# A vision transformer tower on eight cores: halves of x, PSUM banks by result, copies moved off VectorE, new orders

### What is the reference?

```
h = concat(cls_tok, patches @ W.T + b + pos_embed)
h = h + attention(layernorm(h))           # 8 heads of 96, bias by relative position
x2 = layernorm(h)                         # input of the mixing block
normed = layernorm(x2) * g1 + b1
score = sigmoid(normed @ Wr + br)         # one per token
routed = the 6 tokens of lowest score of each image
attn = softmax(q k^T / 4) v @ Wo + bo     # 12 heads of 16, on normed
mix  = (normed + score * pooled) @ Wm + bm
h3 = x2 + where(routed, attn, mix)
out = h + h3 + gelu(layernorm(h3)*g2+b2 @ W1 + bf1) @ W2 + bf2
```

### What was edited?

- **x** lies in memory as two contraction halves (three of the six chunks of 128), each with the three groups in turn; SP issues six loads instead of four, and TensorE does tokens(0, 0), (1, 0), (0, 1), (1, 1), (2, 0), (2, 1). The first half of the query/key weights is loaded ahead of the second half of the value weights; its split is done in three chunks.
- **The bias row** is stored from ScalarE's queue right behind copy_rel; the windows are read ahead of the load of w_o; sum_rel and turn_rel come earlier.
- **PSUM banks** are given by result: each step of each group or unit names a bank of its own in a table, and waits for whatever used that bank last.
- **Copies off VectorE.** The repeated 64 columns of n1, nn2 and n3 are copied by ScalarE (`repeat_*`); so are the biased keys (`bias_k2`), the mix half of the values (`copy_m2`) and the scaled weights of pooled (`lay_spread`); GpSimd makes the unrouted flag (`keep_mask`). ln2 on GpSimd computes its two columns in two instructions.
- **Masked contexts.** probs_values2 now gives heads x slots rows; mask_ctx2 multiplies them with a constant (own head or zero), scatter multiplies both channel halves with the turned, widened selection (`turn_sel`, 108 columns) and so adds the copies up and puts them in place, transposed; copy_ctx2 copies, and project2 adds its product to x2 + mix, which add_merged has put into the same bank by an identity matmul. The identity part of the mix is a matmul of its own too. copy_h3 copies the sum to SBUF behind stats_h3.
- **Feed-forward blocks** are 1 group (111 columns and one of padding) and 2 groups (185 and one).
- **No zero products**: no row of zeros beside bv, copy_vm2 becomes bias_v2 on half the columns, both keep_warm calls go.
- **Orders** of all four engines' lists are new. Of the value blocks only (0, 0) and (1, 0) stay ahead of queries_keys; (0, 1), (1, 1), (2, 0), (2, 1) stand between the first scores and contexts. score_row(0) stands ahead of turn_n2(0), project2(2) ahead of ff1(0, 0), and ff1 of block 1 is no longer interleaved with ff2. On VectorE sum_rel now stands ahead of moments1(2) and split_n1(0), where it came behind split_n1(1).

```diff
-        TOK_BANK, N1_BANK = (0, 1, 2), (3, 4, 5)
-        V_PAIR, QK_PAIR = (3, 0, 1), (2, 3, 0, 1, 2, 3)
-        REL_BANK, REL_AT = 5, 400
-        REP_BANK = 6
-        SCORE_BANK = (0, 1, 3, 0, 1, 0)
-        PT_BANK, CTX_BANK = 4, 5
-        WO_BANK = 2
-        X_BANK, Y_BANK, VM_BANK = (6, 1, 4), (7, 0, 5), 3
-
-
...
+        TOK_BANK, N1_BANK = (5, 6, 4), (1, 3, 0)
+        REL_BANK, REP_BANK = 0, 6
+        V_BANK = ((5, 1), (7, 0), (5, 0))
+        QK_PAIR = (1, 0, 2, 1, 1, 2)
+        SCORE_BANK = (5, 6, 3, 4, 7, 4)
+        PT_BANK = (1, 2, 2, 0, 0, 7)
+        CTX_BANK = (6, 1, 3, 7, 5, 0)
+        WO_BANK, N2_BANK, ROW_BANK = (6, 3, 1), (7, 3, 7), (6, 6, 0)
+        QK2_BANK, VM_BANK, K2_BANK = (7, 2, 4), (0, 3, 7), (5, 4, 2)
+        GATHER_BANK, SEL_BANK, S2_BANK = (7, 2, 5), (4, 5, 5), (0, 3, 2)
+        P2_BANK, PV2_BANK, SCAT_BANK = (4, 4, 2), (3, 3, 7), (6, 0, 4)
+        MIX_BANK, H3_BANK, N3_BANK = (1, 1, 1), (7, 2, 7), (1, 6, 2)
...
+        BLOCK_COLS = (slice(0, AT[1]), slice(AT[1], LIVE))
+        N3_COLS = (slice(0, AT[1] + 1), slice(AT[1] + 1, LIVE + 2))
+        BLOCK_GROUPS = (1, 3)
...
-            at = [PC * n for n in AT] + [PC * LIVE]
-            mid = at[0] + PC // 2 * ROWS[0]
-            sp.dma_start(x_t[:, at[0]:mid], a["x_t"][:, at[0]:mid]).then_inc(ld_x[0], 16)
-            sp.dma_start(x_t[:, mid:at[1]], a["x_t"][:, mid:at[1]]).then_inc(ld_x0b, 16)
-            for g in range(1, G):
-                sp.dma_start(x_t[:, at[g]:at[g + 1]], a["x_t"][:, at[g]:at[g + 1]]).then_inc(ld_x[g], 16)
+            for part in range(2):
+                for g in range(G):
+                    c = x_half(g, part)
+                    sp.dma_start(x_t[:, c], a["x_t"][:, c]).then_inc(ld_x[part][g], 16)
             sp.dma_start(w_v0[:, 0], a["w_v0"][:, 0]).then_inc(ld_v[0], 16)
             sp.dma_start(w_v1[:, 0], a["w_v1"][:, 0]).then_inc(ld_v[0], 16)
             sp.dma_start(rel[:], a["rel"]).then_inc(ld_rel, 16)
+            sp.dma_start(w_qk0[:, 0], a["w_qk0"][:, 0]).then_inc(ld_qk[0], 16)
+            sp.dma_start(w_qk1[:, 0], a["w_qk1"][:, 0]).then_inc(ld_qk[0], 16)
             sp.dma_start(w_v0[:, 1], a["w_v0"][:, 1]).then_inc(ld_v[1], 16)
             sp.dma_start(w_v1[:, 1], a["w_v1"][:, 1]).then_inc(ld_v[1], 16)
-            for n in range(QUADS):
-                sp.dma_start(w_qk0[:, n], a["w_qk0"][:, n]).then_inc(ld_qk[n], 16)
-                sp.dma_start(w_qk1[:, n], a["w_qk1"][:, n]).then_inc(ld_qk[n], 16)
+            sp.dma_start(w_qk0[:, 1], a["w_qk0"][:, 1]).then_inc(ld_qk[1], 16)
+            sp.dma_start(w_qk1[:, 1], a["w_qk1"][:, 1]).then_inc(ld_qk[1], 16)
             rest = slice(CONST["ident"][1], CONST_COLS)
             sp.dma_start(const[:, rest], a["consts"][:, rest]).then_inc(ld_const, 16)
-            sp.wait_ge(rel_copied, 1)
-            sp.dma_start(a["bias_sums"], rel_row[:]).then_inc(sums_written, 16)
-            sp.dma_start(w_o[:], a["w_o"]).then_inc(ld_wo, 16)
             sp.wait_ge(sums_written, 16)
             sp.wait_ge(windows_zeroed, 2)
             row = a["bias_sums"]
             row = bass.AP(tensor=row.tensor, offset=row.offset, ap=[[1, TOKP], [RELW, H1], [1, TOK]])
             sp.dma_start(windows[0:TOKP].rearrange("p (h k) -> p h k", h=H1), row).then_inc(windows_read, 16)
+            sp.dma_start(w_o[:], a["w_o"]).then_inc(ld_wo, 16)
...
+            def repeat_n1(g):
+                n = ROWS[g]
+                act.wait_ge(n1_ready, g + 1)
+                act.copy(n1[0:n, g, E:], n1[0:n, g, E0:E]).then_inc(n1_repeated, 1)
...
+            def copy_m2(g):
+                n = ROWS[g]
+                act.wait_ge(vm2_done, g + 1)
+                act.wait_ge(v2_ready, g + 1)
+                if g == 0:
+                    act.wait_ge(m_padded, 1)
+                act.copy(m2[0:n, g], bank(VM_BANK[g], n, E, E)).then_inc(m2_ready, 1)
...
+            def bias_k2(g):
+                n = ROWS[g]
+                act.wait_ge(k2_turned, g + 1)
+                act.wait_ge(ld_vecs, 16)
+                for k in range(2):
+                    act.activation(k2_t[0:EH, g, k, 0:n], bank(K2_BANK[g], EH, k * n, n), ACT.Identity, bias=bk[:, k:k + 1]).then_inc(k2t_ready, 1)
...
+            def lay_spread(g):
+                n = ROWS[g]
+                act.wait_ge(share_done, g + 1)
+                if g == 0:
+                    act.wait_ge(padded, PADS)
+                act.activation(spread[0:n, g, 0:n], mine[0:n, g, 0:n], ACT.Copy, scale=share[0:n, g:g + 1]).then_inc(spread_ready, 1)
...
+            def copy_h3(g):
+                n = ROWS[g]
+                act.wait_ge(stats3_done, g + 1)
+                act.copy(h3[0:n, g], bank(H3_BANK[g], n, 0, E)).then_inc(h3_copied, 1)
...
+            def mask_ctx2(g):
+                hs = HS[g]
+                dve.wait_ge(pv2_done, g + 1)
...
+                dve.tensor_tensor(ctx2[0:hs, g, :, 0:EH], bank(PV2_BANK[g], hs, 0, 2 * EH).rearrange("p (k e) -> p k e", k=2),
+                                  own.unsqueeze(1).broadcast_to([hs, 2, EH]), ALU.mult).then_inc(ctx2_ready, 1)
...
+            def scatter(g):
+                n, s = ROWS[g], HS[g]
+                if g == 0:
+                    pe.wait_ge(tied_done, 2)
+                    pe.wait_ge(mine_done, 2)
+                if g == 1:
+                    pe.wait_ge(tied_done, 3)
+                    pe.wait_ge(mine_done, 3)
+                pe.wait_ge(selt_copied, g + 1)
+                pe.wait_ge(ctx2_ready, g + 1)
+                for k in range(2):
+                    mm = pe.matmul(bank(SCAT_BANK[g], EH + 1, k * n, n), ctx2[0:s, g, k], sel_t[0:s, g, 0:n], start=True, stop=True)
+                mm.then_inc(scat_done, 1)
...
+            def mix(g):
+                n = ROWS[g]
+                out = bank(MIX_BANK[g], n, 0, E)
+                if g == 0:
+                    pe.wait_ge(h2_ready, 3)
+                if g == 1:
+                    pe.wait_ge(mix_copied, 1)
+                if g == 2:
+                    pe.wait_ge(mix_copied, 2)
+                if g == 0:
+                    pe.wait_ge(ld_bm, 16)
+                pe.wait_ge(m2_ready, g + 1)
+                pe.matmul(out, ident[0:n, 0:n], m2[0:n, g], start=True, stop=False)
+                pe.wait_ge(spread_ready, g + 1)
+                pe.matmul(out, spread[:, g, 0:n], m2[:, g], start=False, stop=True).then_inc(mix_done, 1)
...
+            def add_merged(g):
+                n = ROWS[g]
+                if g == 0:
+                    pe.wait_ge(m2_ready, 3)
+                if g == 1:
+                    pe.wait_ge(p2_copied, 3)
+                if g == 2:
+                    pe.wait_ge(ctx2_ready, 3)
+                pe.wait_ge(mixed_ready, g + 1)
+                pe.matmul(bank(H3_BANK[g], n, 0, E), ident[0:n, 0:n], mixed[0:n, g], start=True, stop=False)
...
             def project2(g):
...
+                pe.matmul(out, ctx2_t[:, g, 0, 0:n], w_o2[:, 0], start=False, stop=False)
+                pe.matmul(out, ctx2_t[:, g, 1, 0:n], w_o2[:, 1], start=False, stop=True).then_inc(h3_summed, 1)
...
```

TensorE's list, from its start to the first result of the second norm (of the rest the diff keeps the same functions in the order named above):

```diff
             warm_up()
             tokens(0, 0)
+            tokens(1, 0)
             tokens(0, 1)
-            tokens(1, 0)
             tokens(1, 1)
-            turn_n1(0)
             tokens(2, 0)
             tokens(2, 1)
+            turn_n1(0)
+            turn_rel()
             turn_n1(1)
             values(0, 0)
-            values(0, 1)
             turn_n1(2)
             values(1, 0)
-            turn_rel()
-            values(1, 1)
-            values(2, 0)
-            values(2, 1)
             queries_keys(0)
             queries_keys(1)
+            repeat_bias()
             queries_keys(2)
-            repeat_bias()
             queries_keys(3)
             scores(0, 0)
+            scores(0, 1)
             queries_keys(4)
-            scores(0, 1)
             queries_keys(5)
+            values(0, 1)
+            values(1, 1)
             scores(1, 0)
             scores(1, 1)
             turn_probs(0, 0)
+            values(2, 0)
+            scores(0, 2)
+            turn_probs(0, 1)
+            values(2, 1)
             probs_values(0, 0)
-            turn_probs(0, 1)
-            scores(0, 2)
+            turn_probs(1, 0)
             probs_values(0, 1)
-            turn_probs(1, 0)
-            project1(0, 0)
-            probs_values(1, 0)
             scores(1, 2)
             turn_probs(1, 1)
+            probs_values(1, 0)
+            project1(0, 0)
             project1(0, 1)
+            turn_probs(0, 2)
             probs_values(1, 1)
-            turn_probs(0, 2)
             project1(1, 0)
+            turn_probs(1, 2)
             project1(1, 1)
+            probs_values(0, 2)
+            score_row(0)
             turn_n2(0)
-            turn_probs(1, 2)
+            probs_values(1, 2)
+            project1(2, 0)
+            project1(2, 1)
+            queries_keys2(0)
+            turn_n2(1)
+            turn_sel(0)
```

932 lines of the change are left out of this document (526 added, 406 removed).

### Where does the old version spend its time?

One profiled execution on the slowest core, in us unless ns is written; L12 is line 12 of the kernel. 1 busy time (PEld: TensorE's weight loads), 2 busy tenths in 40 slices (PEclk: granted clock), 3 DMA queues, 4 the chain that ended last, 5 costly groups with the idle time before them and its releaser, 6 DMA issues.

```text
span 98.7 us, 1699 instructions; the slowest of 8 cores (96.2 to 98.7 us)
## 1 busy us (share of the span) xinstructions
PE 82.5 (84%) x559; PEld 73.3 (74%) x559; DVE 60.7 (61%) x183; ACT 40.6 (41%) x130; POOL 39.1 (40%) x63
## 2 busy tenths in 40 slices
PE   5737998698799958689998799599988978999970
PEld 5636995576788948588896797398868757999950
DVE  0000267955896795799878987996897991522110
ACT  0500056069536393976532131145433238722220
POOL 7300027508905908783952930202602593600000
PEclk9996699999999999999999999985999999999999
DMA  1989999304999980000000000000000000001100
GB/s 14 266 205 284 214 258 240 109 0 98 228 255 235 270 250 3 0 3 7 0 0 0 0 0 7 0 0 0 3 0 0 3 0 7 0 0 35 35 0 23
DMA packets 4284, 7.53 MB, mean 76 GB/s; under 512 B 1090, under 2 KB 2590, under 8 KB 4276
## 3 DMA queue, kind: packets, MB, share of 16 engines
q1 hardware_dynamic: 3748, 6.68, 27.7%
q10 hardware_dynamic: 528, 0.75, 3.1%
HBM read 7.20 MB, written 0.23 MB: 75 GB/s over the span
## 4 chain that ended last, share of the span: by engine, by line
PE 42%; DVE 25%; POOL 10%; issue 8%; DMA 7%; ACT 5%; ACTq 0%; DVEq 0%; POOLq 0%
DMA w_tok<-in_w_tok 7%; PE pair L1342 6%; PE pair L1061 4%; PE pair L1185 4%; POOL w_qk_lo L375 4%; PE pair L1173 3%; DVE logits L764 2%; POOL bias L382 2%; DVE negmax L767 2%; DVE probs_t L779 2%; DVE w_v_hl L726 2%; PE pair L1298 2%; PE pair L1151 2%; DVE n L923 2%; DVE n L715 1%
## 5 line engine op out<-in xcount | busy, mean ns | idle before, releaser
L1061 PE MATMUL pair<-w_tok,x_t 128*111 128x192 f32 (+1 forms) x36 | 7.9, 372 | 2.7 <-DMA w_tok<-in_w_tok 2.7
L554 ACT ACTIVATE logits<-logits,negmax 111x111 f32<-111x111 f32 (+1 forms) x24 | 8.8, 368 | 2.7 <-DVE negmax L767 2.7
L1061 PEld LDWEIGHTS pair<-w_tok,x_t 128*111 128x111 f32 (+1 forms) x36 | 6.6, 196 | 3.6 <-DMA x_t<-in_x_t 2.4
L1185 PE MATMUL pair<-w_o,ctx_t 96*111 96x192 f32 (+1 forms) x48 | 8.7, 328 | 0.1
L390 POOL TENSOR_TENSOR probs<-logits,den_inv 111x444 f32<-111x444 f32 (+1 forms) x6 | 5.1, 844 | 6.8 <-DVE den_inv L772 6.8
L1185 PEld LDWEIGHTS pair<-w_o,ctx_t 96*111 96x111 f32 (+1 forms) x48 | 7.3, 165 | 0.6 <-ACT ctx_t L560 0.4
L705 DVE BATCH_NORM_STATS2 stats<-pair 111x6 f32<-111x192 f32 (+1 forms) x3 | 1.1, 364 | 10.5 <-PE pair L1065 10.5
L616 ACT ACTIVATE x_t<-pair,vecs 128x222 f32<-128x222 f32 (+1 forms) x12 | 4.6, 386 | 5.3 <-PE pair L1327 4.9
L1041 PE MATMUL pair<-warm 128*128 128x128 f32 x34 | 5.9, 340 | 1.1 <-DVE warm L700 1.1
L1342 PE MATMUL pair<-w_ff,x_t 128*111 128x192 f32 (+1 forms) x36 | 6.8, 331 | 0.0
L1173 PE MATMUL pair<-probs_t,v 111*96 111x111 f32 (+1 forms) x48 | 5.6, 258 | 1.3 <-DVE probs_t L779 1.3
(11 more groups left out here) (186 smaller groups left out, 248.3 us busy)
## 6 DMA issues: line engine op xcount, KB each, us to landing
w_qk<-in_w_qk SPq DMA_DIRECT2D x2, 384.0 KB, 9.5
w_tok<-in_w_tok ACTq DMA_DIRECT2D x2, 288.0 KB, 6.4
w_o<-in_w_o SPq DMA_DIRECT2D x1, 576.0 KB, 5.3
w_ff<-in_w_ff SPq DMA_DIRECT2D x1, 576.0 KB, 6.7
rows<-in_rows SPq DMA_DIRECT2D x1, 420.0 KB, 7.3
w_v<-in_w_v SPq DMA_DIRECT2D x2, 192.0 KB, 8.2
w_qk<-in_w_qk SPq DMA_DIRECT2D x2, 192.0 KB, 10.9
w_qk<-in_w_b SPq DMA_DIRECT2D x1, 384.0 KB, 5.2
```

What stands on the lines that cost most here:

```text
L554: act.activation(exp1[0:n, u, i * n:(i + 1) * n], logits[0:n, u, i * n:(i + 1) * n], ACT.Exp, bias=negmax[0:n, u, i:i + 1], accum_out=den1 ...
L1061: pe.matmul(out, x_of(g, c), w_tok[:, c], start=(c == 0), stop=False)
L1185: mm = pe.matmul(bank(WO_BANK, n, 0, E), ctx1_t[:, hd, cols(g)], w_o[:, hd], start=(hd == 0), stop=(hd == H1 - 1))
```

### How fast was the old version?

| | us |
|---|---|
| median of three runs | 101.08 |
| the profiled execution | 100.54 |
| its span on the slowest core (core 5) | 98.7 |
| outside the span | 1.84 |
| spans of the eight cores | 96.2 to 98.7 |

### Did it help?

New time over old: 0.898, so faster.

The kernel after took 91.56 us, the median of four runs (90.37 to 92.00), against 101.42 for the kernel before in the same session (four runs). The ratio is 0.898, with a 95% interval of 0.883 to 0.913: faster by about a tenth. The forecast was 94.4, its range 90.0 to 98.5. The profiled execution took 91.62 us, the span of its slowest core, now core 6, was 89.7, and the eight spans lie between 85.8 and 89.7.

The account below looks back on a forecast made before the run. VectorE was taken to bound the long middle, with TensorE taking over after the change. Front 28.0, middle 47.6, feed-forward 13.5 and end 2.9 gave a 92.0 us span, named as 94.4 us; range 90.0 to 98.5.

Parts of the forecast that it names:

- Rival A: Middle: TensorE packs as densely as in the feed-forward stage, 44.9 us there, -2.7, total 91.7 us; chance 0.20.
- Bias: Front: row copied at 17.0, store 1.3 us, read 3.4 us, so windows at about 21.7 and bias at about 26.4.
- Scores: Front: queries_keys(0) starts at 20.5, scores end at 27.8, first softmax step at 28.0 instead of 32.86, -4.9 us.
- rival B: Front: its gain is lost through late windows or late loads, first softmax at 31 to 32, 97.9 us; chance 0.13.
- rival C: Middle: the clock falls without the dummy matmuls, slow stretches cost 1.8 to 3.6 us, 96.2 to 98.0; chance 0.10.
- The chunks side by side: Front: VectorE and GpSimd weight splits delay each other 0.6 us per chunk, costing 0 to 1 us on the path.
- VectorE, 37.1 us busy: Middle: VectorE gives up 6.9 us and takes in 2.5, from 41.5 to 37.1 busy; 43.6 us at density 0.85.
- TensorE, 40.9 us of loads: Middle: weight loads go from 37.2 us, less 2.5 for dummies, plus 6.2 moved in or added, to 40.9.
- Density 0.86: Middle: TensorE becomes the bound with loads filling 0.86 of the stage, 47.6 us for 49.0, -1.4.
- Banks, "no own term": Banks by result remove waits of one group for another's copy, but were given no gain of their own.
- Feed-forward, -0.4: Last stage: new block sizes cost the same passes, ending the interleaving saves stalls, 13.5 us for 13.9, bounds -1 and +1.
- Rival D: Second layer norm to ff1: ScalarE's order becomes the bound, 18 hand-overs add up to 8.6 us, 104.6 us; chance 0.07.

Follow-up runs that it names:

- a_x_groups: Kernel after with x loaded and multiplied group by group again, not by contraction halves across the groups; 90.24 us.
- a_wv_late: Kernel after with the second half of the value weights (288 KB) loaded behind the windows instead of ahead of the bias row's store; 90.27 us.
- a_ties: Kernel after with four of the waits put back that shared PSUM banks gave the kernel before; 93.78 us.
- a_bias_late: Kernel after with the kernel before's bias chain: late sums and turn, store and windows' read on SP with the load of w_o between; 93.51 us.

### Why the prediction held, and where it did not

The time lay 2.8 us under the forecast and in its range. That it lay as near is in part luck: a gain that was too large in front and one far too small in the middle stood against each other. In the medians the front came 0.8 us later than forecast (28.8 for 28.0), the middle 5.2 us shorter (42.4 for 47.6). Rival A's 91.7 is almost the measured time, and its mechanism is the nearer one, but it too has the front at 28.0 and a middle 2.5 us too long. Step by step:

- **Patches, nothing.** Right: a_x_groups shows no difference.
- **Bias, "bounds 1.3 us (the store)", windows at 21.7.** This step failed. The row was copied at 15.95 on core 6 (forecast 17.0), but the store took 2.4 to 5.2 us, and the windows were used from 23.0 to 25.4. I took the price of a store that was issued when the loads had landed for one that is issued among them. The Trainium skill (DMA: Bandwidth & Descriptors, Queues, rings and completion order) says that a transfer's semaphore write lands only after all earlier writes of that DMA engine, across its queues; a_wv_late agrees, 3.0 us with 288 KB less ahead of it for 4.5.
- **Scores, first softmax at 28.0, -4.9.** Two chains were summed and the later named. TensorE's own one was well sized (queries_keys(0) at 19.0 to 21.9, forecast 20.5, and 7.3 to 7.4 us from there, forecast 7.5), but six cores waited on top of it for the windows: 28.8 in the median, 31.35 on the last core, -3.65 and -1.5. The sign that I named for being wrong, a wait for the windows over 1 us, stood on cores 2, 3 and 6: rival B in part, with rival C's price on core 6 (0.25 us a pass).
- **The chunks side by side, 0 to 1 us on the path.** On core 6 the first chunk's split took 0.42 us on VectorE and the next two 1.80 together, beside GpSimd's 2.30 us of splits. TensorE waited for none of them, so the price was 0.
- **VectorE, 37.1 us busy.** Right: 37.3. (The gaps between two of its instructions come to 0.05 us by the earlier trace rows, 7.5 us over 143, not 0.04.) But dividing by its old density said little: in the last third it has 10.4 of 13.65 us to do, and how much of its share in the stage's gain came through the load and how much through the queue stays open.
- **TensorE, 40.9 us of loads.** Measured 38.8. Of the 2.1 too many, 1.4 stood in the base: core 5's 37.2 us hold a stretch at 1.2 GHz, core 6's 35.8 don't. Ten dummies were 2.3 us of loads (41.18 for 38.84), not 2.5, which goes the other way, so what moved in was 5.4 us and not 6.2.
- **Density 0.86.** This is the term that was mis-sized most, and with it the middle's -1.4 for -5.7: the loads fill 0.92 of the stage, as in the feed-forward stage. I carried VectorE's figure over to TensorE. Rival A had the 0.91 of the feed-forward stage and came to 44.9; on the measured loads, 38.8 / 0.91, it gives 42.6 for the 42.3 measured. What opened it, by experiments in the kernel after: the copies on a second queue (4.2), the dummies gone (2.0), the banks (1.1), 7.3 in all. Against these stand the value blocks and the identity products that moved in or were added (3.5 and 2.0 by the forecast, not tested alone). That nets to -1.8 of -5.7: some 3.9 us belong to parts that were not tried apart, the masked contexts, the other bank ties and the rest of the new orders, and how they share it stays open. The sum is itself an estimate, as the parts need not add up: the dummies cost 2.0 us in the kernel after, but in the kernel before the middle is 0.8 longer without them.
- **Banks, "no own term".** Wrong by at least 1.1 us (a_ties).
- **Feed-forward, -0.4.** Measured -0.68, with as many loads. In the kernel before scatter(2) stood between ff1's chunks, on core 6:

```profile
80.74 0.52 PE L1298 MATMUL pair<-attn,sel_t 96*74 96x192 f32 x2 [0.40 <-ACT attn L603]
```

Its 0.52 us and its wait of 0.40 would make up that difference within 0.3; this was not tried apart, nor was the end of the interleaving with ff2, to which the forecast gave its 0.4. The sizes of the blocks made no difference, 0.11 us a pass as before.
- **Rival D, ScalarE's order.** It did not come: in the middle ScalarE is named as releaser of TensorE for 0.5 us in all. It is busy 27.4 of 42.3 us there. Of the totals ScalarE's 45.8 us (forecast 48) and VectorE's 54.4 (forecast 52) missed by some 2; ff1(0, 0) at 71.6 in the median and 73.7 on the last core lay ahead of the 74 to 77 named.

### What carries over to other kernels?

A chain of transfers and the order of the engine that uses its result are one change: price them together, at the moment in which both end, and give a small store that is issued among queued loads the time until those have landed. Where a stage is held by one engine, divide the next engine's load by the density that it reaches where it is alone (here 0.91, where 0.92 came), and take the load from a core whose clock was full. Dummy matmuls are worth their time only while TensorE has gaps there; take them out in the same step that fills the gaps, not before.

### What did the runs show of the hardware that was not expected?

A store of 2.6 KB took 1.2 to 1.3 us from issue to the step that waits for it when the loads had landed, and 2.4 to 5.2 us on another queue among them. TensorE's clock went to 1.2 GHz behind its wait of 3.12 us on core 6 and behind waits of 2.2 to 3.7 us on seven cores of a_bias_late, and each time that cost about 1.5 us or more (5.87 for 4.36 us); the eighth, with a wait of 2.70, kept 2.4 GHz. In a_x_groups it fell on core 1 behind a wait of 1.90 us and stayed up on core 2 behind one of 2.26, so the length of that one wait does not decide. Taking away ten dummy matmuls of 0.2 us each made the hundred loads of the stage behind them take 14.57 us on core 0, for the 12.62 of an undisturbed core, and the stage 15.31 us for 13.86.
